# Another order for the first pair of a two-level matrix product, and a last row block taken in halves

### What does this kernel compute?

```python
a = (adj + adj.T) * 0.5
a = a + eye(2048)
deg = a.sum(1); dinv = where(deg > 0, deg ** -0.5, 0)
y = (adj @ (dinv[:, None] * a * dinv[None, :])) @ x     # Coefficient2 is adj
out = layernorm(x + y, eps=1e-5)                        # over the 512 of a row
```

### What does the change do?

ScalarE copies the high parts of the first pair's operands in the order 0, 3, 2, 1 and VectorE makes their low parts in the order 0, 3, 1, 2; the waits count accordingly. Other work of VectorE around the first pair is reordered. In the last row block the statistics of columns 256 to 511 are taken after the normalisation of the block before it, those of columns 0 to 255 after the last product; the block is normalised and stored in two halves of 256 columns.

```diff
@@ -170,6 +170,7 @@
         dinv = sb("dinv", [P, NB], F32)
         dinv_half = sb("dinv_half", [P, NB], F32)
         stats = sb("stats", [P, 2, 6], F32)
+        stats_last = sb("stats_last", [P, 2, 6], F32)
         mean_var = sb("mean_var", [P, 2, 2], F32)
         minus_mean = sb("minus_mean", [P, 2], F32)
         var_eps = sb("var_eps", [P, 2], F32)
@@ -361,6 +362,15 @@
                 return a12_lo_first
             return side_r[i % 2]["a11_lo" if name == "a11" else name]
 
+        FIRST_HIGH = [0, 3, 2, 1]
+        FIRST_LOWS = [0, 3, 1, 2]
+
+        def nth_high(j):
+            return FIRST_HIGH.index(j) if j < RING else j
+
+        def nth_low(j):
+            return max(FIRST_LOWS.index(m) for m in range(j + 1)) if j < RING else j
+
         def raw_of(j):
             i, (name, _) = j // 7, PRODUCTS[j % 7]
             return side_f[i % 2][name]
@@ -473,10 +483,12 @@
                     keep_turned(LATE + i)
                 if LATE + i + 1 < 2 * NB:
                     load_strips(LATE + i + 1)
-            for r in range(2):
-                store_out(PAIRS - 1, r)
+            store_out(PAIRS - 1, 0)
+            for h in range(2):
+                sp.wait_ge(s_y, 2 * PAIRS + h)
+                sp.dma_start(out_rows[NB - 1, :, h * H:h * H + H], xy[1][:, 1, h * H:h * H + H]).then_inc(s_out[1], 16)
             for e in range(2):
-                sp.wait_ge(s_out[e], 16 * PAIRS)
+                sp.wait_ge(s_out[e], 16 * (PAIRS + e))
 
         @block.gpsimd
         def _(pool):
@@ -718,7 +730,7 @@
                 j, (_, b) = 7 * i + s, PRODUCTS[s]
                 acc = (acc_x[i % 2], acc_y, acc_x[i % 2], acc_z, acc_x[i % 2], acc_z, acc_x[i % 2])[s]
                 seen = (7 * (i - 1), 7 * (i - 1) + 2, 7 * i + 1, 7 * (i - 1) + 6, 7 * i + 3, 7 * i + 4, 7 * i + 5)[s]
-                pe.wait_ge(s_lo2, j + 1)
+                pe.wait_ge(s_lo2, nth_low(j) + 1)
                 if seen > 0:
                     pe.wait_ge(s_c, seen)
                 hi, lo = ring[j % RING], low_of(j)
@@ -893,13 +905,13 @@
                 keep_some(HALVES[n] - 1)
             z_after(len(REST) - 2)
             side_high(0)
+            side_high(3)
+            side_high(2)
             side_high(1)
             act.wait_ge(s_mm, len(REST))
             z_made(HK - 1, NB - 1 - G, z_bot, s_zb)
             act.wait_ge(s_zb, HK)
             z_high(HK - 1, B21, 2, blocks(z_bot, 2))
-            side_high(2)
-            side_high(3)
             act.wait_ge(s_zd, 4 * HK)
             z_high(HK - 1, T2, 3, z_part(HK - 1, T2, 3, 1, False))
             for j in range(RING, LAST):
@@ -1105,7 +1117,7 @@
 
             def side_low(j):
                 if j < LAST:
-                    dve.wait_ge(s_hi2, j + 1)
+                    dve.wait_ge(s_hi2, nth_high(j) + 1)
                     if j % 7 == 0 and j >= 14:
                         dve.wait_ge(s_mm2, j - 13)
                     nc.vector.tensor_tensor(low_of(j), raw_of(j), ring[j % RING], ALU.subtract).then_inc(s_lo2, 1)
@@ -1126,12 +1138,19 @@
             def statistics(q):
                 i, r = q // 2, q % 2
                 dve.wait_ge(s_c, 7 * i + (6 if r == 0 else 7))
-                nc.vector.bn_stats(stats[:, r], xy[i % 2][:, r]).then_inc(s_stat, 1)
+                if q == 2 * PAIRS - 1:
+                    nc.vector.bn_stats(stats_last[:, 0], xy[1][:, 1, 0:H]).then_inc(s_stat, 1)
+                else:
+                    nc.vector.bn_stats(stats[:, r], xy[i % 2][:, r]).then_inc(s_stat, 1)
                 if q >= 2:
                     dve.wait_ge(s_rstd, q - 1)
                     dve.wait_ge(s_mean, q - 1)
-                dve.wait_ge(s_stat, q + 1)
-                nc.vector.bn_aggr(mean_var[:, r], stats[:, r]).then_inc(s_var, 1)
+                if q == 2 * PAIRS - 1:
+                    dve.wait_ge(s_stat, q + 2)
+                    nc.vector.bn_aggr(mean_var[:, r], stats_last[:].rearrange("p a b -> p (a b)")).then_inc(s_var, 1)
+                else:
+                    dve.wait_ge(s_stat, q + 1)
+                    nc.vector.bn_aggr(mean_var[:, r], stats[:, r]).then_inc(s_var, 1)
 
             def normalise(q):
                 i, r = q // 2, q % 2
@@ -1141,39 +1160,51 @@
                     dve.wait_ge(s_y, q - 1)
                 nc.vector.tensor_scalar(var_eps[:, r:r + 1], mean_var[:, r, 1:2], EPS, None, ALU.add).then_inc(s_veps, 1)
                 dve.wait_ge(s_rstd, q + 1)
-                nc.vector.tensor_scalar(y, y, mean_var[:, r, 0:1], rstd[:, r:r + 1], ALU.subtract, ALU.mult).then_inc(s_y, 1)
+                for part in (y,) if r == 0 else (y[:, 0:H], y[:, H:D]):
+                    nc.vector.tensor_scalar(part, part, mean_var[:, r, 0:1], rstd[:, r:r + 1], ALU.subtract,
+                                            ALU.mult).then_inc(s_y, 1)
 
             z_after(len(REST) - 2)
             side_sum(0, 0)
             dve.wait_ge(s_u8, 1)
             side_low(0)
             side_sum(0, 1)
+            side_low(3)
+            side_sum(0, 2)
             dve.wait_ge(s_mm, len(REST))
             side_low(1)
+            side_low(2)
             dve.wait_ge(s_zh, 4 * HK - 1)
             z_low(HK - 1, B21, 2, blocks(z_bot, 2))
-            side_sum(0, 2)
-            side_low(2)
             add_product(0, 0)
+            side_sum(0, 3)
             dve.wait_ge(s_zh, 4 * HK)
             z_low(HK - 1, T2, 3, z_part(HK - 1, T2, 3, 1, False))
-            side_low(3)
-            side_sum(0, 3)
             add_product(0, 1)
+            side_low(4)
+            side_low(5)
             add_product(0, 2)
+            side_low(6)
+            turn_some(1)
+            add_product(0, 3)
+            side_sum(1, 0)
             for i in range(PAIRS):
                 for s in range(7):
-                    if 7 * i + s >= 3:
+                    if 7 * i + s >= 4:
                         add_product(i, s)
-                    if s == 3 and turns:
+                    if s == 3 and i > 0 and turns:
                         turn_some(1)
-                    if 1 <= s <= 4 and i + 1 < PAIRS:
+                    if 1 <= s <= 4 and i + 1 < PAIRS and (i, s) != (0, 1):
                         side_sum(i + 1, s - 1)
                     if s >= 5:
                         statistics(2 * i + s - 5)
-                    side_low(7 * i + s + RING)
+                    if 7 * i + s >= 3:
+                        side_low(7 * i + s + RING)
                     if i == PAIRS - 1 and s >= 5:
                         normalise(2 * i + s - 5)
+                    if i == PAIRS - 1 and s == 5:
+                        dve.wait_ge(s_c, 7 * i + 5)
+                        nc.vector.bn_stats(stats_last[:, 1], xy[1][:, 1, H:D]).then_inc(s_stat, 1)
 
 
 def kernel(x, adj):
```

### What does the profiler show before the change?

One profiled execution on the slowest core, in us unless ns is written; L12 is line 12 of the kernel. 1 busy time (PEld: TensorE's weight loads), 2 busy tenths in 40 slices (PEclk: granted clock), 3 DMA queues, 4 the chain that ended last, 5 costly groups with the idle time before them and its releaser, 6 DMA issues.

```text
span 393.5 us, 6771 instructions
## 1 busy us (share of the span) xinstructions
PE 379.3 (96%) x2457; PEld 342.5 (87%) x2457; DVE 314.0 (80%) x514; ACT 171.7 (44%) x254; POOL 120.3 (31%) x162
## 2 busy tenths in 40 slices
PE   7999999999999999999999997999999999999994
PEld 6777887888888888888888896999999999999994
DVE  1777879887764889986874799998989898989744
ACT  1655445533325355534324433545463636354620
POOL 1155655632214334523114210404040404040301
PEclk9999999999999999999999999999999999999998
DMA  7999875467373886778878594868696868664001
GB/s 221 343 345 346 237 203 178 141 203 243 111 213 108 255 278 216 220 251 263 261 232 215 154 234 150 220 208 214 204 225 197 213 203 214 196 182 140 28 27 55
DMA packets 69010, 80.15 MB, mean 204 GB/s; under 512 B 6257, under 2 KB 55281, under 8 KB 68977
## 3 DMA queue, kind: packets, MB, share of 16 engines
q1 hardware_dynamic: 65664, 67.66, 59.4%
q10 hardware_dynamic: 3312, 12.06, 8.8%
HBM read 58.72 MB, written 20.97 MB: 203 GB/s over the span
## 4 chain that ended last, share of the span: by engine, by line
PE 87%; DVE 6%; issue 3%; DMA 2%; ACT 1%; SPq 1%; POOLq 0%; POOL 0%; DVEq 0%; ACTq 0%
PE ps L572 26%; PE ps L574 26%; PE ps L573 26%; PE ps L608 4%; PE ps L616 3%; DMA store<-adj 1%; PE ps L578 1%; DVE s L1104 1%; DMA a<-turned_rows 1%; DVE s_r L1111 1%; ACT ring L846 1%; DVE lots_s L920 1%; PE ps L589 1%; DVE turned_late L1016 1%; PE ps L599 0%
## 5 line engine op out<-in xcount | busy, mean ns | idle before, releaser
L572 PE MATMUL ps<-store_lo,ring 128*128 128x256 f32 x328 | 93.0, 283 | 2.1 <-DVE xy L1124 2.1
L573 PE MATMUL ps<-store_lo,ring 128*128 128x256 f32 x328 | 92.8, 283 | 0.0
L572 PE MATMUL ps<-u_hi,w_hi 128*128 128x512 f32 x176 | 69.7, 396 | 0.0
L573 PE MATMUL ps<-u_lo,w_hi 128*128 128x512 f32 x176 | 68.5, 389 | 0.0
L574 PE MATMUL ps<-u_hi,store_lo 128*128 128x512 f32 x176 | 68.5, 389 | 0.0
L572 PEld LDWEIGHTS ps<-store_lo,ring 128*128 128x128 f32 x328 | 62.9, 192 | 2.5 <-DVE a_lo_r L1111 1.6
L573 PEld LDWEIGHTS ps<-store_lo,ring 128*128 128x128 f32 x328 | 63.0, 192 | 0.0
L1016 DVE STREAM_TRANSPOSE turned<-strips 128x512 f32<-128x512 f32 x52 | 52.1, 1081 | 12.6 <-DMA strips<-adj 12.6
L846 ACT ACTIVATE ring<-a 128x1024 fp32r<-128x1024 f32 x32 | 33.9, 1059 | 44.5 <-PE ps L574 31.3
L559 POOL TENSOR_SCALAR minus_mean<-mean_var 128x1 f32<-128x1 f32 x14 | 15.5, 1108 | 109.0 <-DVE mean_var L1134 109.0
L574 PE MATMUL ps<-store_lo,s_r 128*128 128x256 f32 x152 | 43.0, 283 | 0.0
(11 more groups left out here) (129 smaller groups left out, 823.8 us busy)
## 6 DMA issues: line engine op xcount, KB each, us to landing
a<-turned_rows SPq DMA_DIRECT2D x128, 128.0 KB, 3.3
strips<-adj SPq DMA_DIRECT2D x104, 128.0 KB, 3.5
turned_rows<-turned ACTq DMA_DIRECT2D x23, 512.0 KB, 3.4
u_x<-x SPq DMA_DIRECT2D x16, 256.0 KB, 4.3
xy<-x SPq DMA_DIRECT2D x16, 256.0 KB, 2.9
out<-xy SPq DMA_DIRECT2D x16, 256.0 KB, 3.6
lots_s<-adj SPq DMA_DIRECT2D x13, 256.0 KB, 4.2
strips_late<-adj SPq DMA_DIRECT2D x24, 128.0 KB, 3.3
```

The source lines that it names most:

```text
L572: nc.tensor.matmul(out_, hi, mov_hi, start=first, stop=False, skip_group_check=onto)
L573: nc.tensor.matmul(out_, hi, mov_lo, start=False, stop=False, skip_group_check=onto)
```

### What were the times without the change?

| what | value |
|---|---|
| median of three runs | 395.65 us (395.25 to 396.04) |
| profiled execution, its time | 395.25 us |
| its span | 393.5 us |
| PE (TensorE) busy | 379.3 us, 96% |
| DVE (VectorE) busy | 314.0 us, 80% |
| ACT (ScalarE) busy | 171.7 us, 44% |
| low part `s_r<-s,ring` (L1111), mean of 24 | 1228 ns |
| addition `xy<-ps,xy` (L1124), mean of 56 | 419 ns |

### Faster or slower?

Faster: a run takes 0.61% less time than it did.

The changed kernel takes 393.24 us, the median of five runs (393.03 to 394.2), where the kernel before took 395.65 us, also the median of five: a ratio of 0.9939, interval 0.9928 to 0.995, or 2.0 to 2.8 us less. The profiled execution took 393.19 us, its span was 391.4 us.

A forecast was written before the change was run, and what follows sets the result against it. The prediction took TensorE to bound the kernel, busy for 96% of the span, with three waits on VectorE's additions in the first pair. Its sum was 395.65 - 2.6 - 0.2 = 392.85 us, range 392.1 to 394.1.

The forecast's parts named there:

- The mechanism: First pair: TensorE waits 3.67 us for accumulators VectorE frees late; early work and reordered additions were to give 2.6 us.
- The first two waits: First pair, idle 0.73 and 1.55 us: both to go, first addition ending about 227, fourth about 235.6 us.
- The third wait: First pair, idle 1.39 us before the seventh product: not wholly gone, that product starting near 241.2 instead of 243.82 us.
- The end: Last row block: halved statistics and split normalisation with half stores, estimated at 0.2 us net.
- the half of the statistics taken ahead of the last addition: Last row block: what it takes off the 0.69 us after the last addition it costs before it.
- the split normalisation: Last row block: splitting the 0.55 us normalisation lets half the store start about 0.25 us sooner.
- the two terms: First pair (the front) 2.6 us and the end 0.2 us, both taken off 395.65 us.

### Why was the prediction right, and where it was off?

**The cause.** The kernel is faster because TensorE stands still less in the first pair of row blocks: 1.92 us in one wait, where it stood 3.67 us in three. Each stop costs some 0.16 us beside its idle time, so that the pair's seventh product started 2.14 us sooner, and the last matmul of the kernel 2.15 us sooner. With the new order of the first pair alone, and the end of the kernel as before, it took 393.24 us, the time of the whole change; with the new end alone it took 395.91 us, no change against 395.53 in the same series. All of the gain that the traces show is in the first pair. The medians lie 2.4 us apart, the two profiled executions 2.1: that of the kernel before was the fastest of its five runs.

**The mechanism was right.** The prediction held that TensorE waits there for accumulators that VectorE empties late, because sums and low parts of 1.2 us each stand ahead of the additions. It took the gain from work that moves into the time when the last panel is still being multiplied, and counted VectorE's queue on in the new order. Both the early work and the order are needed. With the new order but no early work the kernel took 396.74 us, slower than before: its waits summed to 4.3 us. With the early work but the old order it took 395.21 us, a gain of 0.3 us. Work that is done early only makes room; the room is worth something when the instruction that another engine waits for is moved into it. The Trainium skill, "TensorE: Matmul & The Clock Gate", section "Architectural detail: the array is 16× 32×32, not 1× 128×128", calls VectorE strict FIFO; the trace agrees: an addition whose product had been done since 236.9 us ran at 241.11, behind three sums and a low part.

**The first two waits.** They were to vanish, the first addition ending about 227 and the fourth about 235.6 us. They ended at 227.66 and 236.27, 0.7 us late, and no wait is left before the products that need them, which started at 228.07 and 236.71: 0.4 us were to spare.

**The third wait was mis-sized: VectorE's queue set it, not the transfer.** The seventh product was put at 241.2 us and started at 241.68, so it came 2.1 us sooner than before and not 2.6. The prediction laid what remains to a transfer, the next pair's a12 landing at 238.4, and counted a sum and a low part from there. a12 had landed by 238.29, but VectorE came to the sum that needs it only at 238.83; this is nearly all of the 0.5 us. Two things in its own queue made VectorE late. The additions ran 0.7 us behind the count from the first one on, mostly because one low part ahead of it took 1.76 us beside GpSimd's work, where 1.2 was counted. And sums in a row, each waiting for the one before it, start 1.31 to 1.33 us apart, not the 1.13 us at which independent ones follow each other, 0.4 us more for two. An estimate from these rows: 0.7 us sooner, VectorE would have come to that sum at about 238.2 and waited for a12 after all, for 0.1 us. How far the long wait hangs on the order is shown by a kernel with the fifth addition put ahead of the second sum: the wait of 1.92 us went and the kernel took 392.36 us; waits of 0.42 and 0.49 us appeared in the second pair, as VectorE was still behind.

**The end gave nothing, where 0.2 us was forecast.** From the start of the last matmul to the end of the span it was 5.74 us before and 5.79 us after. Half of the reasoning held: the half of the statistics taken ahead of the last addition delays that addition by what it saves behind it. The addition started 0.63 us after the last matmul's start, not 0.32, and from its start to that of the normalisation it was 2.06 us, not 2.32. With that half of the statistics moved into the 0.66 us in which VectorE waits for GpSimd's power, it did save 0.3 us, 5.46 us to the end. The term that failed is the split normalisation. One instruction of 0.55 us became two that take 0.74 us together. The first half of the store was issued 0.44 us after the normalisation began, little before the 0.57 us of the undivided one, and the second half of the row was ready 0.19 us later than the whole had been. From the start of the normalisation to the end of the span it was 3.10 us before (390.40 to 393.5) and 3.10 us after (388.30 to 391.4). The Trainium skill, "VectorE: DVE Perf Modes", in the section "The TRN2 errata — SBUF-src ops pay a fixed extra latency per instruction", says that an instruction that reads SBUF pays a fixed extra time, so that many small tiles pay it each; the trace agrees, with statistics of 0.42 and 0.43 us in two halves for 0.69 us in one.

**The number came out better than its terms.** By the traces the two terms gave 2.1 us together where 2.8 were forecast. The medians moved by 2.4 us, so that part of the closeness is luck.

**What stays open.** The kernel with half of the statistics moved into the wait for the power has the same first pair as the change, took 394.25 us, and its profiled execution lost 1.5 us in that pair to a halved clock behind the wait that is left. The changed kernel's profiled execution kept the full clock behind its wait of 1.92 us, and its five runs have a mean granted clock of 0.996 or more. Its longest run, 394.2 us, has 0.999, so the clock does not explain it. Why the clock falls in the one kernel and was not seen to fall in the other, and what made that run longer, no run here shows.

### What carries over to other kernels?

Where an in-order engine serves two customers, find in its timeline the instruction that the bounding engine waits for and count what stands ahead of it: filling idle time earlier pays only if that instruction also moves forward. Here the early work alone was worth 0.3 us and the new order alone cost 1.2, while both together made 2.4. Before blaming a transfer for a late operation, compare the landing with the time at which the engine came to it. Splitting a last step to overlap its store costs an extra instruction: here the two halves took 0.19 us longer than the whole, and the end came no sooner.

### What did the runs show of the hardware?

- Behind a wait in the middle of dense work TensorE's clock can fall from 2.4 to 1.2 GHz. In one kernel the granted clock was 0.61 and 0.53 in the two stretches of 2 us behind a wait of 1.98 us, and matmuls followed each other after 0.21 us and not 0.12; in another it was 0.50 behind a wait of 1.80 us. The length of the wait alone does not decide it: the clock stayed at 1.00 behind waits of 2.16 us (the new order without the early work), 1.92 us (the changed kernel), 1.80 us (the first pair alone) and 1.55 us (the kernel before). The Trainium skill, "TensorE: Matmul & The Clock Gate", section "What's actually happening", states two levels of the clock; the traces agree, with 0.50 in every stretch of 1 us that lies wholly in the slow time, and 1.00 around it.
- A slow clock need not cost anything: where the slowed product was followed by a wait on VectorE, the next product started where it was counted to start, at 243.65 us for 243.7.
- Low parts and sums of VectorE of 128x1024 took 1.42 to 1.77 us when they started while GpSimd was working on its three differences, and 1.19 to 1.23 us otherwise, in the traces of all eight kernels. One that had started 0.5 us before the first difference took 1.23 us in the changed kernel. That the one causes the other was not tested.
